# Reordering three in-order queues in a fused vision tower with routed experts: ScalarE copies, GpSimd step order, VectorE waits

### What is the reference?

```python
h = tok_embed(x)                                   # (64, 37, 192)
h = h + attention_1(layernorm(h))                  # 12 heads of 16
x = layernorm(h)                                   # the input of the block ("xall")
x = x + attention_2(layer_norm(x, ln1)) @ proj     # the first residual of the block
xn = layer_norm(x, ln2)
gates = softmax(top_k(xn @ gate_w, 2))
moe = sum_e gates_e * (gelu(xn @ w1_e + b1_e) @ w2_e + b2_e)
out = h + x + moe
```

### What does the change do?

VectorE: the wait at step 24 for all 22 tiles of `xall` becomes a wait per tile at the addition that reads it. ScalarE: `row_hi` moves to the head of the step, ahead of the attention output's copy; `k_ev` of the second layer moves ahead of the two `x_hi` copies. GpSimd: `n_deviation(t)` moves from the end of step t + 24 to the head of step t + 25; `row_low` follows it at the head; `x_lo` moves from the middle of the step to its end, behind the indirect transfers.

```diff
 VectorE
                 for k, t in turned(g):
                     if k == 0:
+                        dve.wait_ge(x_set, t + 1)
                         V.tensor_tensor(xall[:, t, :], o_ps[0:TT, 0:DIM], xall[:, t, :], ALU.add).then_inc(x2, 1)
...
                     dve.wait_ge(pre_set, 1)
-                    dve.wait_ge(x_set, NT)
 ScalarE
             for g in range(END):
                 u = g // 2
+                if 0 <= g - N_AT < NT:
+                    row_hi(g - N_AT)
                 if 1 <= g <= STEPS:
                     o_ev_t(g - 1)
...
+                    if g % 2 == 0 and NP <= u < 2 * NP - 1:
+                        k_ev(u + 1)
                     if g % 2 == 0 and u + 2 < 2 * NP:
                         for j in range(2):
                             x_hi(2 * u + 4 + j)
-                    if g % 2 == 0 and NP <= u < 2 * NP - 1:
-                        k_ev(u + 1)
...
-                if 0 <= g - N_AT < NT:
-                    row_hi(g - N_AT)
                 if 0 <= g - N_AT - 1 < NT:
                     row_two(g - N_AT - 1)
 GpSimd
             for g in range(END):
                 u = g // 2
+                if 0 <= g - O_AT - 1 < NT:
+                    n_deviation(g - O_AT - 1)
+                if 0 <= g - N_AT < NT:
+                    row_low(g - N_AT)
                 if g % 2 == 0 and u + 2 < 2 * NP:
                     pool.wait_ge(tr_done, u + 2)
...
-                if g % 2 == 0 and u + 2 < 2 * NP:
-                    for j in range(2):
-                        x_lo(2 * u + 4 + j)
                 if g == O_AT:
...
-                if 0 <= g - N_AT < NT:
-                    row_low(g - N_AT)
                 if 0 <= g - O_AT - 1 < NT:
                     residual(g - O_AT - 1)
-                if 0 <= g - O_AT < NT:
-                    n_deviation(g - O_AT)
                 for t0, t1 in BATCHES:
                     j = g - (t1 - 1 + RANK_AT + 1)
                     if 0 <= j < t1 - t0:
                         scatter_x(t0 + j)
+                if g % 2 == 0 and u + 2 < 2 * NP:
+                    for j in range(2):
+                        x_lo(2 * u + 4 + j)
```

### Where does the old version spend its time?

The page is one execution under the profiler, slowest core; times in us unless marked ns, Lnnn a source line. Parts: engine busy times, 40 slices in busy tenths (PEclk is TensorE's granted clock), DMA queues, the critical chain, the costliest instruction groups (busy, mean ns, idle before and its releaser), DMA issues.

```text
span 627.9 us, 19476 instructions
## 1 busy us (share of the span) xinstructions
PE 537.2 (86%) x7374; PEld 459.6 (73%) x7375; DVE 338.2 (54%) x784; ACT 279.7 (45%) x521; POOL 359.5 (57%) x549
## 2 busy tenths in 40 slices
PE   6899999999998899998888875106999999999992
PEld 5788887677776788786777664105888888888881
DVE  3444545576764566866675765501554455445551
ACT  0532433677777467674665631003434333333310
POOL 1833756698989235478576657860255445544454
PEclk9999999999999799997798955556999999999997
DMA  8654542747656112122331211312134232333210
GB/s 263 204 148 143 146 124 66 212 148 215 178 170 171 52 54 64 42 65 69 101 80 29 59 23 28 80 42 65 34 64 57 45 45 53 47 54 54 38 13 2
DMA packets 57554, 55.65 MB, mean 89 GB/s; under 512 B 10131, under 2 KB 50337, under 8 KB 57486
## 3 DMA queue, kind: packets, MB, share of 16 engines
q1 hardware_dynamic: 44366, 47.26, 26.1%
q0 software_dynamic: 13120, 7.42, 8.6%
HBM read 29.29 MB, written 26.75 MB: 89 GB/s over the span
## 4 chain that ended last, share of the span: by engine, by line
PE 63%; ACT 10%; POOL 9%; issue 7%; DVE 6%; DMA 3%; SPq 1%; POOLq 0%; DVEq 0%; ACTq 0%
PE psum L680 13%; PE psum L693 12%; ACT ptbuf L1109 7%; PE psum L452 6%; PE psum L417 6%; PE psum L508 4%; PE psum L498 4%; PE psum L534 4%; POOL slots L1311 3%; PE psum L544 2%; PE psum L522 2%; PE psum L582 2%; PE psum L666 2%; PE psum L583 2%; DMA lnq<-in_ln 1%
## 5 line engine op out<-in xcount | busy, mean ns | idle before, releaser
L1359 POOL DMA_INDIRECT out<-wq,dest x52 | 80.8, 1554 | 98.1 <-DVE wq L1018 86.2
L824 DVE TENSOR_REDUCE mx<-psum 111x12 f32<-111x1332 f32 x44 | 67.9, 1543 | 44.9 <-PE psum L498 39.0
L1311 POOL DMA_INDIRECT slots<-rows,pos_i x44 | 62.9, 1429 | 15.9 <-issue 15.9
L452 PE MATMUL psum<-xq,wq 128*128 128x222 f16 x528 | 70.3, 264 | 0.0
L1109 ACT ACTIVATE ptbuf<-psum 111x1332 f32<-111x1332 f32 x44 | 56.4, 1281 | 23.5 <-PE psum L522 23.5
L1196 ACT ACTIVATE qkbuf<-psum 128x1536 f32<-128x1536 f32 x26 | 37.7, 1452 | 64.0 <-DVE wq L1008 37.9
L680 PE MATMUL psum<-wq,w1ah 128*128 128x256 f16 x312 | 60.5, 275 | 0.2 <-issue 0.2
L417 PE MATMUL psum<-embbuf 128*111 128x192 f32 x264 | 48.3, 341 | 6.9 <-DMA embbuf<-in_x 6.9
L1189 ACT COPY wq<-psum 128x768 f16<-128x768 f16 x26 | 20.8, 798 | 74.5 <-PE psum L666 74.5
L452 PEld LDWEIGHTS psum<-xq,wq 128*128 128x128 f16 x528 | 48.9, 99 | 6.4 <-issue 3.9
L693 PE MATMUL psum<-w2h,wq 128*128 x312 | 51.3, 246 | 0.0
(11 more groups left out here) (181 smaller groups left out, 1341.8 us busy)
## 6 DMA issues: line engine op xcount, KB each, us to landing
slots<-w2l SPq DMA_DIRECT2D x16, 970.0 KB, 7.5
embbuf<-in_x SPq DMA_DIRECT2D x22, 333.0 KB, 4.2
embbuf<-in_w SPq DMA_DIRECT2D x24, 192.0 KB, 4.1
embbuf<-in_w SPq DMA_DIRECT2D x8, 576.0 KB, 5.4
embbuf<-in_w SPq DMA_DIRECT2D x8, 384.0 KB, 3.4
ptbuf<-slots SPq DMA_DIRECT2D x13, 194.0 KB
vtbuf<-slots SPq DMA_DIRECT2D x13, 194.0 KB
rows<-in_wqkv_a SPq DMA_DIRECT2D x2, 480.0 KB
```

The lines of the kernel that those rows point to most:

```text
L452: last = nc.tensor.matmul(ps[:, n * 2 * TT:(n + 1) * 2 * TT], w, xx.rearrange("p b t -> p (b t)"), start=(i == 0), stop=(i == 4))
L824: V.tensor_reduce(slots_of_mx[:, :, 0:MT], s_ps.rearrange("p i (m t) -> p i m t", t=TT), AX, ALU.max, negate=True).then_inc(max_top, 1)
L1311: pool.indirect_dma_start(slots, bass.IndirectOffsetOnAxis(ap=pos_i[0:r, i, t:t + 1], axis=0), rows[0:r, t, :], None, bounds_check=NROWS - ...
L1359: pool.indirect_dma_start(by_token, bass.IndirectOffsetOnAxis(ap=dest[:, p, j:j + 1], axis=0), yg[:, p, j, :], None, bounds_check=last_row ...
```

### What were the times without the change?

| what | value |
|---|---|
| time, median of 3 | 629.41 us (625.38 to 631.06) |
| profiled execution, its own time | 629.85 us, span 627.9 us |
| busy PE / PEld / DVE / ACT / POOL | 86% / 73% / 54% / 45% / 57% |
| chain that ended last | PE 63%, ACT 10%, POOL 9%, issue 7%, DVE 6%, DMA 3% |
| 44 indirect transfers of rows, GpSimd (L1311) | 62.9 us busy, mean 1429 ns |
| 44 exponentials, ScalarE (L1109) | 56.4 us busy, mean 1281 ns |
| GpSimd busy, 205 to 300 us / 300 to 372 us | 51.20 of 95 us / 45.72 of 72 us |
| granted TensorE clock, 205 to 300 us / 300 to 372 us | 0.92 / 0.88 |

### What happened to the run time?

Faster: a run takes 2.7% less time than it did.

The kernel with the change takes 611.43 us (median of 10 runs, 610.97 to 614.00) against 629.70 us before: ratio 0.9731, 95% interval 0.9703 to 0.9758, so 18.3 us less by the medians. Ratios are taken over the fast runs of either kernel, so they can differ a little from the quotient of the medians. The profiled execution took 609.0 us with a span of 607.2 us, 20.7 us under the span before.

A forecast was written before the change was run, and what follows sets the result against it. From step 24 to the end of the transfers no engine is full; a ring across four in-order queues (VectorE, ScalarE, TensorE, GpSimd) was taken to bound the steps. 629.4 - 4.5 - 2 - 9 = about 614 us, range 602 to 624.

The forecast's parts named there:

- stall at step 24: VectorE holds its row maxima 5.86 us for GpSimd's last block input; the wait per tile was to save 4.5 us.
- the clock behind it: After the wait at step 24 TensorE ran 7.02 us at clock 0.53; some 2 us were to come back.
- the steady steps: Of 12.6 us of VectorE's waits for the deviation and 6.5 us of ScalarE's for the pair, half, 9 us, saved.
- the tail: Transfers after the last exponential, up to the experts: the same transfers one after another, so 0 us gained.
- Order on ScalarE costs nothing: ScalarE's reordered copies in the steps: each copy stays as long as it was, so no cost was counted.
- The way to slower: In ten steps GpSimd's transfers delay the deviation, VectorE waits 3 us each, tail delayed alike: about 640 us; slower by over 1% 0.04.

### Why was the prediction right, and where its steps were not?

The prediction was 614 us, from 4.5 us for a stall at step 24, 2 us for the clock behind it, 9 us for the steady steps, and nothing for ScalarE's order and for the tail (from the last exponential to the experts). The measured time was 611.4 us (ratio 0.9731, interval 0.9703 to 0.9758, against 629.7 us).

**The main cause.** In the kernel before, GpSimd was held at two places where it did not have to be: by ScalarE's late copy of the high part of the rows, and by the wait for VectorE's statistics ahead of its transfers (the wait of the deviation, the root of the variance that VectorE's scale needs). For that copy GpSimd waited 45.0 us between 205 and 375 us of the trace before, and 13.3 us after. VectorE in turn was held once by GpSimd, at step 24. With VectorE's wait made per tile alone the kernel took 5.97 us less (ratio 0.9917). With only the rows' two parts (ScalarE's high part and GpSimd's low part) at the heads of their steps it took 12.1 us less (ratio 0.9806); its trace has 10.9 us of that in steps 24 to 43 (162.80 us for 173.65 us) and none in the tail. The tail's 5.1 us came only where the rows' parts and the deviation had both moved. That is 6.5 us at step 24, 5.1 us in the tail, and the rest, by the medians some 6.7 us, in the steps from 35 on.

**The stall at step 24: right, in its terms too.** The prediction said that the wait for all 22 block inputs costs 4.5 us and the clock behind it 2 us. From exponential 23 to the maxima of step 24 the kernel before took 6.62 us and the one after 2.35 us, 4.27 us less; from these maxima to exponential 24 it took 5.97 us at a clock of 0.59 and then 4.28 us, 1.69 us less; step 25 took 7.15 and then 6.64 us. That is 6.5 us in sum, and the per-tile wait alone measured 6.48 us in these two steps. The Trainium skill, "TensorE: Matmul & The Clock Gate", section "What's actually happening", has the array throttled by default and released by activity. The trace agrees: TensorE was at 1.00 up to 204.66 us, worked only 4.09 of the 6.62 us before that, and ran its next stretch at a mean of 0.59, between the levels of 1.2 and 2.4 GHz.

**The steady steps: the size near, by luck in part, and the reason half wrong.** The prediction took half of VectorE's waits for the deviation and of ScalarE's waits for GpSimd's normalised pair of tiles, 9 us. Steps 26 to 43 fell from 153.91 to 144.94 us, 9.0 us; a second profile of the same kernel gave 149.35 us, 4.6 us, and the medians leave some 6.7 us. The half was a choice and no reading of the trace. It blamed the deviation first, and its place gave the steps nothing that was measured: moved alone to the head of the step it left the time at a ratio of 1.0042, with 4.1 us less in steps 35 to 39 and 6.2 us more in the other steps from 24 on, and put back inside the whole change it left steps 26 to 43 at 149.54 against 149.35 us. Nor was the gain spread over the waits: steps 26 to 34 took 68.77 us before and 68.84 us after, although the scale waited up to 2.4 us for the deviation in them. Those waits were covered, as the prediction said of part of them. Behind the wait of 2.42 us, for one, VectorE still stood idle for 0.48 us until TensorE's next scores were ready, so it held nothing up.

The gain lies in steps 35 to 39, 51.20 us before and 42.36 after. There a chain of queues closed: the rows' low part on GpSimd stood behind ScalarE's late copy, so the transfers and then the next normalised pair were late, so ScalarE's high parts of the pair waited 2.34 us, and the keys' copy behind them made TensorE wait 1.40 us. With the rows' parts moved alone the pair began 0.87 us after the exponential of step 34 where it had begun 1.85 us after it, TensorE no longer waited there, and step 35 took 10.57 us. On top came the clock: step 35 took 13.55 us at a mean clock of 0.67, and 9.73 us at 1.00 after the change. Steps 36 and 37 behind it took 18.60 and then 15.21 us. That the pair no longer stands behind ScalarE's late copy was the half of the reason that held.

**"Order on ScalarE costs nothing": wrong.** Each copy stays as long as it was, but what stands behind a copy that waits pays its wait. The copy of the keys alone, moved ahead of ScalarE's two high parts of the pair, took 8.5 us off by the medians (ratio 0.9891, 0.9840 to 0.9942), 5.7 us of it in steps 35 to 39 of the trace. And the early high part of the rows is the move on ScalarE that lets GpSimd run ahead: with the rows' parts moved alone GpSimd waited 8.3 us for it from 205 to 375 us, with the deviation moved alone 42.0 us. The two cures don't add: with the keys put back, the whole change still took 611.7 us.

**The tail: the step that failed.** The prediction counted 0 there, because the same transfers stay one after another. They do, in both kernels, some 1.65 us from one start to the next where nothing stands between them, but the tail also depends on how many are left when the last exponential starts, 22 before and 20 after, and on what stands between them. From that exponential to the experts it took 55.69 us before and 50.57 us after. Before, GpSimd issued a tile's two ready transfers only after the rows' low part and after the deviation of a later tile, which waits for statistics at the end of VectorE's step; right behind the last exponential the wait for the rows was 4.57 us. With the rows alone moved the tail stayed at 55.84 us, with the deviation alone moved at 55.52 us, with both it was 50.6 us: each was a barrier by itself, and both had to go. (The pair's low parts moved too wherever the tail got shorter, but the program has none of them left in the tail.) This 5.1 us was missing from the sum. The other places gave 13.2 us by the medians where the sum had 15.5 us, so the two misses partly cancel, and that the total came within 3 us of the forecast is in part luck.

**The way to slower** was that the deviation behind the transfers makes VectorE wait longer. That mechanism is real: moved alone, the deviation's wait rose from 18.9 to 39.1 us in total. Even so the kernel lost only 0.4%. In the whole change the wait fell to 9.0 us, because GpSimd waits less for the rows and reaches the head of its step early. The 640 us that the prediction gave for this way can't be checked against it: it doesn't say how ten waits of 3 us and the tail add up to that.

### What carries over to other kernels?

In an in-order queue ask of each instruction what ready work stands behind its wait, not how long the instruction takes: ready transfers stood up to 5 us behind statistics that they don't need. Where two waits stand ahead of the same work, taking one away can measure as nothing, and two moves that cure the same stall don't add, so try the parts both alone and as the whole with one put back. A stall behind which TensorE's clock falls can cost more than its own length: in step 35 gaps of 2.5 us in all, 1.4 us of them ahead of one transpose, stood before matmuls that then kept TensorE busy 3.5 us longer than at the full clock.

### What did the runs show of the hardware that was not expected?

- The clock may fall or not at the same place of the same program. In two profiles of the changed kernel, step 31 took 8.99 us at a clock of 1.00 and 10.64 us at 0.84, and step 35 took 9.73 us at 1.00 and 11.28 us at 0.85. Both come after a pause of TensorE behind VectorE's chain of small operations for the expert choice, 1.93 us ahead of L534 in step 35. Each fall costs some 1.6 us. The window of step 35 in the second profile, where TensorE was busy 9.15 us with 127 matmuls and in the first 7.48 us with 125:

```profile
281.28:292.56 11.28, 9.15 (x127) 7.39 (x126) 7.62 (x23) 4.76 (x13) 10.46 (x15) 0.85 0.15 40
```

- GpSimd's residual addition (L1287), 0.51 to 0.62 us in all 22 places before, took 1.97 us in three places after, and 1.97 or 1.98 us in three places of the second profile too. All of them run beside VectorE's low part of an expert's weights (L804), which has two SBUF inputs; timelines of GpSimd and VectorE, kernel after:

```profile
304.26 1.97 POOL L1287 TENSOR_TENSOR h<-h,rows 111x192 f32<-111x192 f32 x1
...
304.43 1.35 DVE L804 SCALAR_TENSOR_TENSOR w2l<-embbuf,w2h 128x1152 f16<-128x1152 f32 x1
```

The addition ends 0.45 us after VectorE's operation does, as if it had stood still meanwhile. The Trainium skill, "SBUF — State Buffer", section "SBUF: two separate sides", says that a VectorE operation with two SBUF inputs and a GpSimd operation that reads SBUF exclude each other on a shared pair of ports, and the one that starts first holds it. The three places agree that one stands still, but not on which: by the records the one that stood still had started 0.17 or 0.18 us earlier. No run here isolates it. None of the three additions stands in the chain that ended last. VectorE pays in other places: its subtraction on the maxima (L827), 0.17 us at its median, took 1.58, 0.95 and 1.60 us in three places of the kernel before, each beside operations of GpSimd, and nowhere more than 0.43 us after.
